# Routing by token number alone, with the gate weights stored behind the token rows, in a gated attention and mixture-of-experts block on one core

## The edit

The table holds token numbers alone (39 columns instead of 117), and VectorE builds both halves of its right-hand side. The weights of each token, eight with zeros where an expert isn't chosen, are computed on GpSimd and stored behind its row in DRAM, so that a row has 264 numbers; each step copies the column of its expert (`w_tile`). SyncE issues its stores ahead of the first gather and the load of `b2` behind it; the last two quarters of the last expert's weights are loaded, split on ScalarE after the first two steps and completed on VectorE in steps 1 and 2. The numbers of the experts (`etile`) are computed ahead of the table's result instead of behind it.

```diff
+ROW = D + EXPERTS
-        RH = AT[:, 2048:2048 + PAIRS * 3 * MTILES // 2]....rearrange("p (n a m) -> p n a m", a=3, m=MTILES)
+        RH = AT[:, 2048:2048 + PAIRS * MTILES // 2]....rearrange("p (n m) -> p n m", m=MTILES)
-        xs = AT[:, 3584:4096].rearrange("p (s n) -> p s n", s=2)
+        xs = BUF[:, 0:2 * ROW].rearrange("p (s n) -> p s n", s=2)
-        tab_ps = PS[:, 7, 256:256 + 3 * MTILES]
+        tab_ps = PS[:, 7, 256:256 + MTILES]
+        cw_rows = xn2_dram[:, D:ROW].rearrange("(t p) e -> p t e", p=P)
...
         @block.sync
+            sp.wait_ge(cw_ready, 1)
+                sp.dma_start(cw_rows, cw).then_inc(st_cw, 16)
             early = slice(0, TAIL[ADDED_IN_DRAM].start)
+            sp.wait_ge(x_beta, early.stop)
+            sp.dma_start(out_t[:, early, :], X[:, early, :]).then_inc(st_x, 16)
             for k in range(B):
-                if k == 1:
-                    sp.wait_ge(x_beta, early.stop)
-                    sp.dma_start(out_t[:, early, :], X[:, early, :]).then_inc(st_x, 16)
-                if k < 2:
-                    ... (load of quarter QUARTERS * EXPERTS - 2 + k)
+                if k == B - 1:
+                    for s in range(2):
+                        sp.wait_ge(ga[s], 16)
+                    ... (load of b2, before at k == 2 behind the store)
                 sp.wait_ge(z_gelu, TPB * (k + 1))
                 sp.dma_start(acc_rows[:, tiles, :], XN2T[:, tiles, :]).then_inc(st_acc[k], 16)
+            for q in range(QUARTERS * EXPERTS - 2, QUARTERS * EXPERTS):
+                low_written(sp, q - 2)
+                sp.dma_start(stage_of(q % 2, q % QUARTERS), quarter_of(EXPERTS - 1, q % QUARTERS)
+                             ).then_inc(ld_last[q % QUARTERS], 16)
...
         @block.gpsimd
-            for v in range(2):
-                last_low(v)
-            for a, factor in enumerate((tokid[:, :], w16[:, 0, 1, :], w16[:, 1, 1, :])):
-                pool.tensor_tensor(RH[:, n, a, :], eq_hi[:, n, :], factor..., ALU.mult).then_inc(pool_oh, 1)
-            for v in range(2, QUARTERS):
-                last_low(v)
+            pool.wait_ge(sinv_ready, 1)
+            ... (5 small operations: cw = 2 * sinv * (oh1 + share * oh2))
+            pool.wait_ge(st_cw, 16)
             for s in range(2):
                 pool.wait_ge(st_xn2[s], 16 * TILES // 2)
             def gather(g, u):
+                wait(pool, w_taken, i - 1)
             gather(0, 0)
             gather(0, 1)
+            for v in range(2):
+                last_low(v)
             for k in range(B):
                 pool.wait_ge(st_acc[k], 16)
...
         @block.scalar
-                if t in (1, 5, 9):
-                    last_high(1 + t // 4)
+                if t == 1:
+                    last_high(1)
             def mix(g, u):
+                if static and i < 2:
+                    late_high(2 + i)        # one ACT.Copy of 128 x 1024, W_SCALE
...
         @block.vector
-            ... (wtok and w16, five operations)
+            dve.reciprocal(sinv, den).then_inc(sinv_ready, 1)
-            for a, factor in enumerate((tokid[:, :], w16[:, 0, 0, :], w16[:, 1, 0, :])):
-                dve.tensor_tensor(RH[:, 0:TILES, a, :], eq_hi[:, 0:TILES, :], factor..., ALU.mult)
+            for k in range(CHOICES):
+                dve.tensor_tensor(RH[:, n, :], eq_hi[:, n, :], tokid..., ALU.mult)
             for n in range(0, PAIRS, 8):
                 dve.tensor_tensor(OH_lo[:, n:n + 8, :], ..., ALU.is_equal).then_inc(oh_ready, 1)
+            ... (etile: before behind the first token numbers)
             dve.wait_ge(tab_mm, 1)
-            ... (copy, sum of the weight halves, gidx and sidx ahead of the first token numbers)
+            link(dve.tensor_copy(tab[:, 0, :], tab_ps))
+            link(dve.tensor_scalar(gidx[:, :], tab[:, 0, :], -1.0, 0.0, ALU.add, ALU.max))
+            def weights_of(i, s, r, e):
+                wait(dve, ga[s], 16 * r)
+                dve.tensor_copy(w_tile[:, s:s + 1], xs[:, s, bass.ds(e + D, 1)]).then_inc(w_taken, 1)
             def mix(g, u):
+                if static and i in (1, 2):
+                    q = QUARTERS * (EXPERTS - 1) + 1 + i
+                    dve.wait_ge(hi_done, q + 1)
+                    dve.scalar_tensor_tensor(W16[:, q, 1, :], stage[:, q % 2, :], W_SCALE, W16[:, q, 0, :],
+                                             ALU.mult, ALU.subtract).then_inc(pool_lo, 1)
                 token_numbers(i + 2, u, g + 1)
                 ... (two copies of the hidden rows, L1040)
-                    dve.tensor_scalar(ys[:, s, :], ys[:, s, :], col(tab[:, 1, :], i - 1), ...)
+                    dve.tensor_scalar(ys[:, s, :], ys[:, s, :], w_tile[:, s:s + 1], ...)
                 hidden_low(0)
+                wait(dve, y_ready, i)
+                weights_of(i + 1, 1 - u, ..., dve.value_load(col(etile, i + 1), ...))
                 hidden_low(1)
...
         @block.tensor
             for k in range(PAIRS):
-                if k == TILES:
-                    pe.wait_ge(pool_oh, 3)
                 m = pe.matmul(tab_ps, OH_lo[:, k, :], RH[:, k, ...], start=(k == 0), stop=(k == PAIRS - 1))
-            pe.wait_ge(pool_lo, QUARTERS * EXPERTS)
+            pe.wait_ge(pool_lo, QUARTERS * (EXPERTS - 1))     # and QUARTERS * EXPERTS at step 3
```

More of the change, by code:

```diff
@@ L99, in build @@
         OH_lo = AT[:, 0:2048].bitcast(f16).rearrange("p (n m) -> p n m", m=P)
-        RH = AT[:, 2048:2048 + PAIRS * 3 * MTILES // 2].bitcast(f16).rearrange("p (n a m) -> p n a m", a=3, m=MTILES)
+        RH = AT[:, 2048:2048 + PAIRS * MTILES // 2].bitcast(f16).rearrange("p (n m) -> p n m", m=MTILES)
         sm = AT[:, 3920:4080].rearrange("p (a t) -> p a t", t=TILES)
-        assert PAIRS * P // 2 == 2048 and 2048 + PAIRS * 3 * MTILES // 2 <= 3920
+        assert PAIRS * P // 2 == 2048
         g16 = AT[:, 0:1024].bitcast(f16).rearrange("p (a j n) -> p a j n", a=2, j=HC)
@@ L137, in build @@
         zero_rows = R2[:, 1220:1220 + D]
+        cw2 = R2[:, 1220:1220 + P].rearrange("p (t e) -> p t e", e=EXPERTS)
         b1_rows = R2[0:EXPERTS * HC, 1732:1732 + P]
@@ L172, in build @@
         etile = sb("etile", [1, MTILES], i32)
-        w16 = sb("w16", [P, 2, CHOICES, TILES], f16)
+        w_tile = sb("w_tile", [P, 2])
         gslot = sb("gslot", [P, 2], i32)
@@ L224, in build @@
             sem(n) for n in "xsTl_ready gl_ready yb_ready y_ready gi_ready".split()]
-        eq_ready, pool_oh, etile_ready, xTl_ready = [
-            sem(n) for n in "eq_ready pool_oh etile_ready xTl_ready".split()]
+        eq_ready, etile_ready, xTl_ready, sinv_ready, wchain, cw_ready, st_cw, w_taken = [
+            sem(n) for n in "eq_ready etile_ready xTl_ready sinv_ready wchain cw_ready st_cw w_taken".split()]
         ld_f = [sem(f"ld_f{k}") for k in range(len(TAIL))]
@@ L267, in build @@
         out_t = out.rearrange("b (t p) d -> p (b t) d", p=P)
-        xn2_rows = xn2_dram.rearrange("(t p) d -> p t d", p=P)
+        xn2_rows = xn2_dram[:, 0:D].rearrange("(t p) d -> p t d", p=P)
+        cw_rows = xn2_dram[:, D:ROW].rearrange("(t p) e -> p t e", p=P)
+        cw = RT[0]
         acc_rows = acc_dram[0:TOKENS, :].rearrange("(t p) d -> p t d", p=P)
@@ L406, in _ @@
                                  ).then_inc(st_x2T[v % 2], 16)
+            sp.wait_ge(cw_ready, 1)
+            with nc.allow_non_contiguous_dma(reason="eight weights a token"):
+                sp.dma_start(cw_rows, cw).then_inc(st_cw, 16)
             early = slice(0, TAIL[ADDED_IN_DRAM].start)
+            sp.wait_ge(x_beta, early.stop)
+            sp.dma_start(out_t[:, early, :], X[:, early, :]).then_inc(st_x, 16)
             for k in range(B):
-                if k == 1:
-                    sp.wait_ge(x_beta, early.stop)
-                    sp.dma_start(out_t[:, early, :], X[:, early, :]).then_inc(st_x, 16)
-                if k < 2:
[L413 to L420, removed]
+                if k == B - 1:
+                    for s in range(2):
+                        sp.wait_ge(ga[s], 16)
                     for half in range(2):
@@ L424, in _ @@
                                  .rearrange("p (e n) -> p e n", e=EXPERTS)).then_inc(ld_b2, 16)
+                tiles = slice(TPB * k, TPB * (k + 1))
+                sp.wait_ge(z_gelu, TPB * (k + 1))
+                sp.dma_start(acc_rows[:, tiles, :], XN2T[:, tiles, :]).then_inc(st_acc[k], 16)
+            for q in range(QUARTERS * EXPERTS - 2, QUARTERS * EXPERTS):
+                low_written(sp, q - 2)
+                sp.dma_start(stage_of(q % 2, q % QUARTERS), quarter_of(EXPERTS - 1, q % QUARTERS)
+                             ).then_inc(ld_last[q % QUARTERS], 16)
             for s in range(2):
@@ L529, in last_low @@
                 pool_low(pool, QUARTERS * (EXPERTS - 1) + v, v % 2)
-            for v in range(2):
-                last_low(v)
-            pool.wait_ge(eq_ready, 1)
-            pool.wait_ge(o_mm, TILES)
-            n = slice(TILES, PAIRS)
```

(81 more changed lines are left out.)

## The program it belongs to

```python
flat = layernorm(x).reshape(-1, 256)                  # 2048 tokens
probs = softmax(flat @ gate_W)                        # 8 experts
topk_w, topk_idx = top_k(probs, 2); topk_w /= topk_w.sum(-1, keepdims=True)
out = 0.5 * gelu(flat @ shared_W + shared_b)
for e in range(8):
    out += combine[:, e:e+1] * (gelu(flat @ W1[e] + b1[e]) @ W2[e] + b2[e])   # combine: topk_w at topk_idx
x = x + tanh(g_ffn) * (layernorm(out) * gamma + beta)
```

## The kernel as it stood

| what | before |
|---|---|
| median of 3 runs | 521.3 us |
| the profiled execution: its own time | 520.46 us |
| the profiled execution: span of the trace | 518.7 us |
| mean granted TensorE clock over the span | 0.944 |
| busy share PE, DVE, ACT, POOL | 88%, 68%, 59%, 52% |
| granted TensorE clock, 190 to 199 us | 0.91 |
| granted TensorE clock, 199 to 210 us | 0.50 |
| granted TensorE clock, 210 to 220 us | 0.61 |
| granted TensorE clock, 220 to 228 us | 0.79 |
| granted TensorE clock, 228 to 240 us | 0.86 |
| granted TensorE clock, 240 to 480 us | 1.00 |

### Profiler output for the unedited kernel

The page is one execution under the profiler, slowest core; times in us unless marked ns, Lnnn a source line. Parts: engine busy times, 40 slices in busy tenths (PEclk is TensorE's granted clock), DMA queues, the critical chain, the costliest instruction groups (busy, mean ns, idle before and its releaser), DMA issues.

```text
span 518.7 us, 10792 instructions
## 1 busy us (share of the span) xinstructions
PE 456.1 (88%) x2672; PEld 291.5 (56%) x2673; DVE 350.2 (68%) x810; ACT 307.9 (59%) x697; POOL 270.0 (52%) x263
## 2 busy tenths in 40 slices
PE   4898689999999999989999999999999999999400
PEld 3777356776677655546555555555555555555200
DVE  0688689998999539926666666666666666666374
ACT  1599778787777736215555555555555555655232
POOL 4455689898899864422334434343333333343243
PEclk9999999999999896679999999999999999999955
DMA  6953234332333245611222222222222222222158
GB/s 243 371 160 121 82 127 128 113 114 84 107 123 122 85 138 179 207 61 35 38 42 41 40 40 40 40 40 40 40 40 40 41 36 43 36 38 40 24 165 159
DMA packets 36589, 47.57 MB, mean 92 GB/s; under 512 B 3345, under 2 KB 32082, under 8 KB 36434
## 3 DMA queue, kind: packets, MB, share of 16 engines
q1 hardware_dynamic: 26064, 33.82, 19.8%
q0 software_dynamic: 8864, 11.67, 14.3%
q10 hardware_dynamic: 1634, 1.75, 1.1%
HBM read 32.29 MB, written 12.85 MB: 87 GB/s over the span
## 4 chain that ended last, share of the span: by engine, by line
PE 55%; DVE 21%; ACT 7%; issue 6%; DMA 5%; POOL 5%; DVEq 1%; SPq 0%; ACTq 0%; POOLq 0%
PE PS L1365 20%; PE PS L1377 13%; PE PS L1355 8%; PE PS L1381 7%; DVE mx L869 3%; DVE rsum L893 2%; DVE AT L882 2%; PE PS L1150 2%; PE PS L1334 2%; POOL WE L299 2%; DVE AT L986 2%; ACT stage L292 2%; PE PS L1213 2%; POOL AT L497 1%; ACT WE L636 1%
## 5 line engine op out<-in xcount | busy, mean ns | idle before, releaser
L747 ACT ACTIVATE AT<-PS,b1T 128x128 f32<-128x128 f32 x312 | 88.3, 365 | 92.4 <-PE PS L1355 92.4
L1029 DVE SCALAR_TENSOR_TENSOR AT<-AT 128x512 f16<-128x512 f32 x78 | 54.0, 692 | 82.4 <-ACT AT L752 82.4
L1365 PE MATMUL PS<-WE,R 128*128 x468 | 109.1, 384 | 0.0
L572 POOL DMA_INDIRECT acc_rows<-AT,sslot x39 | 62.7, 1608 | 86.5 <-DVE AT L1057 86.5
L1377 PE MATMUL PS<-WE,AT 128*128 x312 | 103.7, 379 | 2.3 <-ACT AT L752 1.8
L1381 PE MATMUL PS<-WE,AT 128*128 x312 | 85.1, 273 | 0.4 <-DVE AT L1029 0.2
L551 POOL DMA_INDIRECT AT<-xn_rows,gslot x39 | 38.6, 991 | 87.8 <-DVE gslot L1003 78.5
L299 POOL TENSOR_TENSOR WE<-stage,WE 128x1024 f16<-128x1024 f32 (+1 forms) x32 | 68.6, 2148 | 22.0 <-ACT stage L292 21.6
L1365 PEld LDWEIGHTS PS<-WE,R 128*128 128x128 f16 x468 | 46.3, 99 | 48.2 <-issue 2.5
L1040 DVE COPY AT<-PS 128x512 f32<-128x512 f32 x78 | 50.0, 680 | 6.2 <-PE PS L1365 5.8
L752 ACT ACTIVATE AT<-AT 128x512 f16<-128x512 f32 x78 | 49.1, 629 | 2.5
(11 more groups left out here) (173 smaller groups left out, 780.9 us busy)
## 6 DMA issues: line engine op xcount, KB each, us to landing
stage<-L_ffn_W SPq DMA_DIRECT2D x30, 512.0 KB, 3.5
X<-x SPq DMA_DIRECT2D x4, 512.0 KB, 13.7
xn_rows<-BUF SPq DMA_DIRECT2D x16, 128.0 KB, 1.7
XR<-BUF SPq DMA_DIRECT2D x16, 128.0 KB, 2.0
acc_rows<-XR SPq DMA_DIRECT2D x4, 512.0 KB, 3.2
AT<-acc_rows SPq DMA_DIRECT2D x3, 512.0 KB, 5.5
out<-X SPq DMA_DIRECT2D x1, 1280.0 KB, 7.2
WE<-L_xattn_Wk SPq DMA_DIRECT2D x2, 512.0 KB, 6.9
```

The costliest lines, as they stand in the source:

```text
L572: pool.indirect_dma_start(acc_dram, bass.IndirectOffsetOnAxis(ap=scol[s], axis=0), ys[:, s, :], None, compute_op=ALU.add).then_inc(sc[s], 16)
L747: m = act.activation(g32[:, j, :], PS[:, 2 + h, P * (j % 4):P * (j % 4 + 1)], ACT.Gelu, bias=b1T[:, bass.ds(e * HC + j, 1)], scale=1 / W_S ...
L1029: dve.scalar_tensor_tensor(g16[:, 1, part, :].rearrange("p j n -> p (j n)"), g32[:, part, :].rearrange("p j n -> p (j n)"), H_SCALE, g16[: ...
L1365: m = pe.matmul(PS[:, h, :], xsT16[:, a, c, :], wp, start=(n == 0 and a == HIGH), stop=(n == 3))
```

## Timing with the edit

Change in run time: -1.5%.

The changed kernel takes 512.09 us (median of 4, 511.58 to 515.44) against 520.88 us, a ratio of 0.9852 with a 95% interval of 0.9818 to 0.9885. Timed again, the comparison gave 0.983 (0.9797 to 0.9863); every ratio here leaves out executions that took over 1.5% longer than the fastest of the same kernel, there two of 8 (522 and 524 us, at a lower mean TensorE clock). The profiled execution took 511.58 us, its span is 509.8 us (before: 518.7).

What follows compares the result with a forecast made beforehand. The change acts between 198 us and the third expert step, with TensorE's half-clock arrival limiting the table and TensorE binding the 39 unchanged steps behind. Terms -1.7 - 1.0 + 1.6 give about -1 us: 520 us, range 514 to 525.

Steps and rivals of the forecast that it cites:

- TensorE comes to the table only at 215.09 us, out of shared matmuls at half clock: Ahead of the first gather: TensorE's arrival at the table matmuls, taken from the kernel before, limits what earlier one-hots save.
- the gain of the faster one-hots: At the table matmuls: one-hots ready several us sooner than 218.2 us, but worth only some 0.8 us.
- its own bounds for the table's end: All 32 table matmuls in a row would end near 217.9 to 218.7 us, against 218.84 us before.
- forecast for gather and transposes: After the table: first gather and first transposes come about 1.7 us sooner.
- VectorE's part: Ahead of the table: VectorE builds less, no longer beside GpSimd's products, so its one-hots are ready several us sooner.
- From the table to the token numbers: Ahead of the first gather: 1.6 us shrink to about 0.7 us as four VectorE operations leave this path; 0.9 us gained.
- The second stretch at half clock: Around the first transposes: TensorE idles less ahead of them, which may spare part of this stretch; 1 us on average.
- The low halves in steps 1 and 2: VectorE forms a 128x1024 low half ahead of the copies TensorE transposes; some 0.8 us of each shows, 1.6 us lost.
- The way to the slower side: In all 39 steps: weight copy with register load doesn't fit VectorE's wait, adds 0.25 us each, 530 us; slower chance 0.20.

## Looking back

### Why the prediction was wrong

The forecast was 520 us (514 to 525); measured were 512.1 us. The main cause of the gain: the first gather waits for two engines, and the change moved both. Before, VectorE's one-hots ended at 218.16 us and TensorE came to the table matmuls at 215.09 us; after, at 207.22 and 205.96 us. Neither alone pays. With GpSimd's low half moved later in the kernel before, TensorE, at full clock, was ready by 207 us, but it waited 7.89 us for the one-hots, which that move made 2.0 us later, and the clock fell in the wait: 522.91 us, where the kernel before took 521.11 us beside it. Had the one-hots stayed where they were, the table could have come not even 0.7 us sooner, since it ended at 218.82 us. With the low half put back early in the changed kernel, the one-hots were ready at 208.3 us, and it took 522.29 us because TensorE, at half clock, came at 216.04 us. With both moved it takes 512.09 us.

- **The step that failed: "TensorE comes to the table only at 215.09 us, out of shared matmuls at half clock".** The prediction took the half clock as given and so capped the gain of the faster one-hots at 0.8 us, near the upper end of its own bounds for the table's end (0.1 to 0.9 us). But the shared tiles before the table are the same matmuls at either level: four of them take 2.08 us at 1.2 GHz (clock 0.50) and 1.13 us at 2.4 GHz (clock 1.00). In the profiled execution of the changed kernel the clock stayed at 1.00 through them, and TensorE came 9.1 us sooner. Where the half clock came after all, with the low half put back early, the forecast was near: the first gather started 2.45 us sooner than in the kernel before (forecast for gather and transposes: 1.7 us; the 32 narrower matmuls took 1.19 us there), the lead at tile 2 was 0.4 us, and the execution took 520.87 us. So it is mainly this premise that made the miss. One row stood ahead of the stretch: TensorE idling 1.75 us for VectorE, whose 128x128 comparison took 1.45 instead of 0.29 us beside a GpSimd operation that the change moves away. That the idle made the clock fall isn't shown.
- **VectorE's part was seen and undersized.** The prediction said several us; from the mask of chosen experts to the last one-hot 22.9 us became 13.0 us. Of these 9.9 us the one-hots gave 3.9 us (8.41 to 4.54), the products for the right-hand sides 3.8 us (three in 5.22 us beside GpSimd's own products, now two in 1.44 us) and one cast of 128x32 numbers, no longer beside GpSimd's subtraction, 1.4 us (1.90 to 0.49). What the neighbour costs shows within one run, that of the kernel before with the low half later: a group of one-hots took 3.06 us beside GpSimd's subtraction and 1.14 us without it. The Trainium skill, "SBUF — State Buffer", section "Who interferes with whom", says that a VectorE instruction with two SBUF inputs contends with a GpSimd instruction that reads SBUF, and that the one that comes second waits. The trace of the kernel before agrees: the comparison started at 192.82 us, inside GpSimd's subtraction of 191.94 to 194.12 us, and ended at 194.27 us, behind it.
- **From the table to the token numbers** 1.6 us were to become 0.7 us. From the copy of the table to the second copy of token numbers they took 0.7 us, but the copy came late: the last table matmul ended at 207.65 us, and VectorE, which now computes the experts' numbers ahead of the copy, was at them until 208.31 us. From the end of the table matmuls 1.65 us became 1.37 us, so that 0.3 us of the forecast 0.9 us came in.
- **The second stretch at half clock** was to give back 1 us. From the first gather to the first transposes of hidden rows 11.1 us became 9.5 us: 1.6 us.
- **The low halves in steps 1 and 2** were to cost 0.8 us each. In step 2 TensorE idled 0.76 us behind VectorE's low half. In step 1 another wait hid it: the gather of the third tile's rows waited until 222.12 us for the last store of start values, which was issued at 216.23 us, behind the last Gelu of the shared part, and TensorE waited for its rows until 225.40 us. The lead of 13.0 us at tile 0 shrank to 10.3 us at tile 1 and 9.4 us at tile 2, and the span ended 8.9 us sooner. The prediction had no term for that wait. Putting that store ahead of the load of b2 didn't give it back (516.45 us): the store landed in 3.3 instead of 5.0 us, but the gather's rows came at 227.30 us, with the DMA share at 0.81 instead of 0.45. Which transfer is behind the loss stays open.
- **The way to the slower side**, a weight copy that costs 0.25 us in each step, didn't show: from tile 2 to the end the lead changed by 0.5 us.

What stays open is what makes the clock fall. With the low half early nine of ten executions of the changed kernel had a mean clock under 0.945, without it two of 12 (and, on the same chip as the nine of ten, two of 7 with the store of start values moved, which is the same program up to the first gather), so the low half's place matters. The idle may matter as well: with four more operations on VectorE and no low half early it was two of four. But there an idle of 1.88 us was followed by no fall in the profiled execution, and in two others the fall came ahead of the wait for VectorE. A run meant to fill that idle, with the low half early, only moved it; six of its twelve executions had a mean clock under 0.945, and in the profiled one, at 0.950, the clock fell as well. The Trainium skill, "TensorE: Matmul & The Clock Gate", Part 1, says that the gate's timing runs free of the kernel's start, so that the same kernel meets it at varying points. The executions agree so far: one and the same program had mean clocks from 0.931 to 0.967 and took 511.5 to 524.2 us.

### What to carry to other kernels

A stretch at half clock in one trace is no fixed cost: here the same matmuls ran at either level, even in executions of one program. Price both levels, and ask what the change moves ahead of the stretch, before using it as a bound. Where two engines meet at one point, write down both arrival times and what moves each; here moving one gave nothing (522.9 and 522.3 us) and both gave 9 us. And where a small VectorE operation takes several times its usual length, look for a GpSimd operation beside it: it can matter though it isn't on the path itself.

### What the runs showed that was not expected

- TensorE stayed at half clock through some 17 us of shared matmuls in which it was busy all the time (clock 0.50 and 2.00 of every 2.00 us from 198 to 216 us in the kernel before), and through 36 us in one execution of the changed kernel (191 to 227 us), but in four other profiled executions, one of the changed kernel and three of variants, the same matmuls kept the clock of 1.00 that they began with.
- Moving one DMA ahead of another on the same queue went with a longer third one, on another queue: the third gather's rows came 5.5 us after its issue with the load of b2 and two weight loads beside it, and 3.3 us in the changed kernel, where the load of b2 had been issued 7.9 us earlier.
